# A new order of TensorE's side work inside a Mamba scan

## The diff under test

Five tables replace the fixed places of the shared pieces. Negative states, or those above 15, lie in the chunk before or behind. The w1 pieces go from states -2, 0, ... 12 to -4, -2, ... 10; the w3 pieces stay at -2, 0, ... 12; the w2 pieces go from -2, 0, ... 12 to -2, -1, 2, 3, 6, 7, 9, 10. ScalarE's copies of the w1 pieces go from 4, 6, ... 18 to 3, 5, ... 17. VectorE's last copy of a w2 pair goes from state 14 to 12. The fetches of weights stand at other places in SyncE's queue. On TensorE the front mean goes from state 6 to 4, the output product from 6 to 5, the first u products from 9 and 10 to 8 and 9, the second from 11 and 12 to 10 and 12. On ScalarE the row copy goes from state 8, behind the exponentials of the softplus, to state 7, ahead of them, and the copies of the output product and of the front mean go from 12 to 11.

```diff
--- before.py
+++ after.py
@@ -318,6 +318,13 @@
             return X[:, row, half * GT:(half + 1) * GT] if isinstance(row, int) else \
                 X[:, ds(row, 1), half * GT:(half + 1) * GT].rearrange("p a q -> p (a q)")
 
+        PIECE_AT = ((-4, -2, 0, 2, 4, 6, 8, 10), (-2, 0, 2, 4, 6, 8, 10, 12), (-2, -1, 2, 3, 6, 7, 9, 10))
+        FETCH_AT = ((0, 0, 1, 2, 3, 4, 6, 7), (0, 1, 2, 3, 4, 5, 7, 8), (0, 0, 2, 3, 4, 5, 6, 7))
+        H1_OUT = (3, 5, 7, 9, 11, 13, 15, 17)
+        GATED_AT = (0, 2, 4, 6, 8, 10, 12, 14)
+        Y_OUT = (6, 10, 14)
+        Y_LAST = 12
+
         def group_of(b, j):
 
             return 2 * b - 2 + j // GC
@@ -449,9 +456,10 @@
                     g, k = b * JC + j, j % 2
                     front = not (last and j == JC - 1)
 
-                    def weights(q):
-                        if not first and not (last and j == JC - 1 and q + WRING >= PH):
-                            next_piece(b, j, q)
+                    def weights(at):
+                        for q in range(PH):
+                            if FETCH_AT[j % GC][q] == at and not first and not (last and j == JC - 1 and q + WRING >= PH):
+                                next_piece(b, j, q)
                     if front:
                         store_c(g + 1, 1 - k, b * (JC // 2) + (j + 1) // 2)
                     weights(0)
@@ -472,6 +480,8 @@
                     if front:
                         store_dtu(g + 1, 1 - k, 0)
                         spread_dtu(g + 1, 1 - k, 0)
+                    weights(6)
+                    if front:
                         spread_dt(g + 1, 1 - k, 1)
                         store_dtu(g + 1, 1 - k, 1)
                     if first and j < 4:
@@ -482,8 +492,8 @@
                         sp.wait_ge(s_wsd, 16 * (2 * PH + 1))
                         for n in range(WRING):
                             load_piece(n)
-                    weights(6)
                     weights(7)
+                    weights(8)
                     if front:
                         spread_dtu(g + 1, 1 - k, 1)
             batches(sp, batch)
@@ -960,12 +970,11 @@
                             square(g + 2, f_cen, f_sq, cen, sq, f_var)
                         if not first:
                             G, phase = group_of(b, j), j % GC
-                            if phase == 0 and n >= 4 and n % 2 == 0:
-                                h1_copy(G, n // 2 - 2, E1)
-                            if phase == 1 and n in (0, 2):
-                                h1_copy(G, n // 2 + 6, E1)
-                            if phase == 2 and n in (6, 10, 14):
-                                y_to_x(G, b - 1, j // GC, (n - 6) // 4, E1)
+                            for q in range(PH):
+                                if phase == H1_OUT[q] // NS and n == H1_OUT[q] % NS:
+                                    h1_copy(G, q, E1)
+                            if phase == 2 and n in Y_OUT:
+                                y_to_x(G, b - 1, j // GC, Y_OUT.index(n), E1)
                         if n == 2:
                             if front:
                                 silu_u(g + 1, 1 - k)
@@ -973,14 +982,14 @@
                             if not first and j % GC == 1:
                                 shared_silu(group_of(b, j))
                             exp_and_ln()
-                        if late3 and n == 8:
-                            rows_copy(g - 3, 1 - k, M1)
                         if front and n == 4:
                             bc_hi(g + 1, 1 - k)
                         if front and n == 5:
                             abs_relu(g + 1, 1)
                         if front1 and n == 6:
                             front_rsqrt(g + 2)
+                        if late3 and n == 7:
+                            rows_copy(g - 3, 1 - k, M1)
                         if front and n == 7:
                             abs_relu(g + 1, 0)
                             exps(g + 1)
@@ -999,7 +1008,7 @@
                                 mean_copy(g - 2, mcp2, M1[:, STAT:STAT + CP], b_mean, b_mc, b_cen)
                         if late and n == 14:
                             square(g - 2, b_cen, b_sq, xn(lj), sq2, b_var)
-                        if n == 12:
+                        if n == 11:
                             if behind:
                                 out_copy(g - 1, bb, bj)
                             if front0:
@@ -1220,9 +1229,9 @@
                             gate_y(g - 1, 1 - k, 1)
                         if n == 11:
                             gate_y(g, k, 0)
-                        if not first and j % GC == 1 and n % 2 == 0:
-                            shared_gate(group_of(b, j), n // 2, E1)
-                        if not first and j % GC == 2 and n == 14:
+                        if not first and j % GC == 1 and n in GATED_AT:
+                            shared_gate(group_of(b, j), GATED_AT.index(n), E1)
+                        if not first and j % GC == 2 and n == Y_LAST:
                             v.wait_ge(e_ps, 3 * PH * group_of(b, j) + 3 * PH)
                             nv.tensor_copy(xgroup(b - 1, j // GC, RR - 1), E1).then_inc(e_y, 1)
                         v.wait_ge(m_dA, i + 1)
@@ -1690,25 +1699,27 @@
                             z_first(g + 1, 1 - k)
                         if front and n == 8:
                             z_second(g + 1, 1 - k)
-                        if n == 6:
+                        if n == 4 and front0:
+                            pe.wait_ge(f_abs, 2 * g + 4)
+                            mean_of(xchunk(b if j < JC - 3 else b + 1, (j + 3) % JC), f_mean, M0[:, STAT:STAT + CP])
+                        if n == 5 and behind:
                             after(pe, f_abs, 2 * g + 4 if front else 2 * NCH)
-                            if front0:
-                                mean_of(xchunk(b if j < JC - 3 else b + 1, (j + 3) % JC), f_mean, M0[:, STAT:STAT + CP])
-                            if behind:
-                                out_product(g - 1, bb, bj)
-                        if front1 and n in (9, 10):
-                            u_first(g + 2, k, n - 9)
-                        if front1 and n in (11, 12):
-                            u_second(g + 2, k, n - 11)
+                            out_product(g - 1, bb, bj)
+                        if front1 and n in (8, 9):
+                            u_first(g + 2, k, n - 8)
+                        if front1 and n in (10, 12):
+                            u_second(g + 2, k, (n - 10) // 2)
                         if front1 and n == 14:
                             projections(g + 2, k)
-                        if not first and n % 2 == 0 and n < 14:
-                            piece(group_of(b, j), b - 1, j // GC, j % GC, n // 2 + 1)
-                        if n == 14 and not (last if j == JC - 1 else first):
-                            if j == JC - 1:
-                                piece(group_of(b + 1, 0), b, 0, 0, 0)
-                            else:
-                                piece(group_of(b, j + 1), b - 1, (j + 1) // GC, (j + 1) % GC, 0)
+                        for q in range(PH):
+                            if not first and PIECE_AT[j % GC][q] == n:
+                                piece(group_of(b, j), b - 1, j // GC, j % GC, q)
+                        for q in range(PH):
+                            if PIECE_AT[(j + 1) % GC][q] == n - NS:
+                                if j == JC - 1 and not last:
+                                    piece(group_of(b + 1, 0), b, 0, 0, q)
+                                elif j < JC - 1 and not first:
+                                    piece(group_of(b, j + 1), b - 1, (j + 1) // GC, (j + 1) % GC, q)
             batches(pe, batch)
             L0, L1 = LGRP, LGRP + 1
             add_pair(NCH - 1, 1, NS - 1)
```

## The computation

```python
def _conv_ref(x, ...):            # a Mamba block, 2304 steps and a token in front
    u, z = split(seq @ in_proj_w.T)
    u = silu(causal_conv4(u) + conv_b)
    dt, Bm, Cm = split(u @ x_proj_w.T);  dt = softplus(dt @ dt_proj_w.T + dt_proj_b)
    A = -exp(A_log)
    def step(h, inputs):          # 256 inner channels, 16 states each
        h = exp(dt_t[:, :, None] * A) * h + (dt_t * u_t)[:, :, None] * B_t[:, None, :]
        return h, einsum('bdn,bn->bd', h, C_t)
    return ((ys + u * D) * silu(z)) @ out_proj_w.T

def _ffn_ref(t, ...):             # 8 experts, 2 of them per token, and one shared expert
    y = sum over the 2 chosen experts of  w * ((silu(t @ w1[e]) * (t @ w3[e])) @ w2[e])
    shared = (silu(t @ sw1) * (t @ sw3)) @ sw2
    return y + shared

x = x + _conv_ref(_ln_c(x), ...)  # x is (4, 512, 24, 24)
t = tokens(x)
out = from_tokens(t + _ffn_ref(_ln_t(t), ...))
```

## Where the time went without the edit

| | before |
|---|---|
| median of 2 runs | 2513.24 us |
| the profiled execution's own time | 2514.68 us |
| span of the trace | 2512.9 us |
| TensorE (PE) busy | 2163.7 us, 86% |
| VectorE (DVE) busy | 1300.5 us, 52% |
| ScalarE (ACT) busy | 1031.0 us, 41% |
| GpSimd (POOL) busy | 1220.7 us, 49% |
| mean granted TensorE clock | 0.908 |

### One profiled run, no edit

One profiled execution on the slowest core, in us unless ns is written; L12 is line 12 of the kernel. 1 busy time (PEld: TensorE's weight loads), 2 busy tenths in 40 slices (PEclk: granted clock), 3 DMA queues, 4 the chain that ended last, 5 costly groups with the idle time before them and its releaser, 6 DMA issues.

```text
span 2512.9 us, 30004 instructions
## 1 busy us (share of the span) xinstructions
PE 2163.7 (86%) x8124; PEld 1181.8 (47%) x8125; DVE 1300.5 (52%) x2051; ACT 1031.0 (41%) x2087; POOL 1220.7 (49%) x1133
## 2 busy tenths in 40 slices
PE   4577778888888888888877878999999999999995
PEld 3233435555555545555544653444444444444443
DVE  2499998887987888879887401111111111111112
ACT  2678777666666776766763110111111011111010
POOL 1598997787877777878865161111111111111110
PEclk7676788988988989989988999999999999999997
DMA  3555555444555454445552541131313223131116
GB/s 122 138 153 151 142 149 134 118 116 125 131 133 132 126 131 125 116 120 133 137 133 87 200 156 28 25 125 18 124 25 125 84 67 117 24 125 25 25 21 159
DMA packets 158600, 271.83 MB, mean 108 GB/s; under 512 B 18496, under 2 KB 105640, under 8 KB 155904
## 3 DMA queue, kind: packets, MB, share of 16 engines
q1 hardware_dynamic: 147264, 247.65, 34.8%
q0 software_dynamic: 11200, 22.63, 5.0%
HBM read 222.63 MB, written 51.79 MB: 109 GB/s over the span
## 4 chain that ended last, share of the span: by engine, by line
PE 55%; DVE 16%; issue 12%; ACT 6%; DMA 5%; POOL 4%; SPq 1%; DVEq 0%; POOLq 0%; ACTq 0%
PE pair L1773 20%; PE single L1785 12%; DVE WALL L1234 11%; PE pair L1533 5%; PE single L1451 3%; DMA u<-xrows,gix 3%; PE pair L1539 2%; PE single L1446 2%; POOL slots L718 2%; DVE pair L1215 2%; PE pair L1624 2%; ACT WALL L951 1%; POOL WALL L683 1%; PE single L1519 1%; PE single L1473 1%
## 5 line engine op out<-in xcount | busy, mean ns | idle before, releaser
L683 POOL TENSOR_TENSOR WALL<-WALL 128x768 f32<-128x768 f32 x384 | 695.4, 1815 | 179.6 <-DVE WALL L1234 124.8
L1234 DVE TENSOR_TENSOR_SCAN WALL<-WALL,carry,pair 128x384 f32<-128x384 f32 x640 | 611.2, 996 | 0.2
L1773 PE MATMUL pair<-WALL,zz 128*128 x1376 | 599.3, 593 | 1.8 <-ACT zz L1049 1.0
L951 ACT ACTIVATE WALL<-WALL,AnR 128x384 f32<-128x384 f32 x768 | 420.0, 607 | 77.7 <-DVE WALL L1234 67.4
L1773 PEld LDWEIGHTS pair<-WALL,zz 128*128 128x128 f32 x1376 | 258.7, 191 | 311.8 <-issue 311.8
L751 POOL DMA_INDIRECT yrows<-sp,aix x43 | 68.2, 1586 | 689.9 <-ACT sp L1061 637.6
L1363 DVE SCALAR_TENSOR_TENSOR sp<-XA,tab,pair 128x512 f32<-128x512 f32 x86 | 64.3, 747 | 591.6 <-ACT XA L1055 591.6
L1533 PE MATMUL pair<-XA,WALL 128*128 128x288 f32 x1024 | 306.2, 452 | 9.7 <-DVE XA L1171 9.7
L1785 PE MATMUL single<-WALL,sp 128*128 x688 | 303.1, 593 | 2.7 <-issue 1.5
L1055 ACT ACTIVATE XA<-pair 128x512 f32<-128x512 f32 x86 | 51.4, 597 | 578.8 <-PE pair L1773 578.8
L1533 PEld LDWEIGHTS pair<-XA,WALL 128*128 128x128 f32 x1024 | 214.9, 214 | 89.2 <-issue 19.8
(11 more groups left out here) (247 smaller groups left out, 2364.7 us busy)
## 6 DMA issues: line engine op xcount, KB each, us to landing
WALL<-dtd SPq DMA_DIRECT2D x384, 192.0 KB, 3.9
WALL<-in_L_ffn_w_dram SPq DMA_DIRECT2D x24, 2048.0 KB, 13.7
WALL<-wsd SPq DMA_DIRECT2D x144, 256.0 KB, 2.9
WALL<-crows SPq DMA_DIRECT2D x96, 192.0 KB, 3.8
dtd<-sp SPq DMA_DIRECT2D x96, 192.0 KB, 3.1
WALL<-wsd SPq DMA_DIRECT2D x16, 768.0 KB, 4.8
X<-in_x_dram SPq DMA_DIRECT2D x4, 1152.0 KB, 6.7
xrows<-rows SPq DMA_DIRECT2D x24, 192.0 KB, 2.1
```

Source lines behind the costliest of these rows:

```text
L683: pool.tensor_tensor(hC[m], hs[:, (NS * j + n) % HRING, :, :], Cs[k][:, n % NPH // 2, :].unsqueeze(1).to_broadcast([P, HALF, T]), ALU.mult ...
L951: a = nsc.activation(dA[(NS * j + n) % AHEAD][:, e, :], dtR[:, h * NQ + c + e, :], ACT.Exp, scale=AnR[:, c + e, h, q:q + 1])
L1234: scan = nv.tensor_tensor_scan(hs[:, m, e, :], dA[(NS * j + n) % AHEAD][:, e, :], dBu[e], init, ALU.mult, ALU.add)
L1773: last = mm(bank[2 * w + q][:, :], xT[k][:, r, :], WALL[:, ds(off + (w * RR * I + r * I + q * 512), 512)], start=(r == 0), stop=(r == RR - 1))
```

## Expected

The prediction took waits between nearly full VectorE and TensorE in 18 chunks as the bound, chiefly TensorE's crowded states 4 to 13. Gains in w1, w2 and w3 chunks summed to 27 us: 2513 to 2486 us, 2455 to 2512 in 8 of 10.

## Timing with the edit

Faster: a run takes 3.5% less time than it did.

The changed kernel takes 2425.49 us (median of 2 runs, 2425.38 to 2425.59), against 2513.24 us: a ratio of 0.9651, 95% interval 0.9609 to 0.9692. That is 88 us or 3.5% less; forecast were 27.

The account below looks back on a forecast made before the run.

Parts of the forecast that it names:

- The ceiling of 160 us: Later 18 chunks: each loses 7 to 11 us to waits between VectorE and TensorE, all the order can win.
- The step that failed first: w1 chunk, states 0 to 3: TensorE's idle 5.5 us read as waiting for VectorE.
- The forecast's other gap: w1 chunk, around states 0 to 3: TensorE idle 3.2 us, waiting for VectorE.
- The term that was left out: ScalarE's copies get one state more of slack, shortening waits mostly off the path; no us given.
- The crowded states: w1 chunk, states 4 to 13: TensorE works without a gap and holds VectorE back by 2 to 3 us.
- the forecast's sum: About 2 us for each of 6 w1 chunks, 1.5 per w2, 1 per w3: 27 us.
- its 3.1 us each: VectorE's step of two scans and two products; states 4 to 13 would last it some 28 us.
- The fixed total: TensorE's total stays, so the whole 160 us isn't expected.
- The output product and the mean: Output product leaves state 6 for less-queued state 5, evening the load by under 1 us; mean not mentioned.
- The pieces: w1 chunk: state 12's piece, about 2.1 us, leaves the full stretch; w2: five stay in states 4 to 12.
- The rival: Pieces need predecessors' ScalarE copies one state earlier, fetches move: 1.5 us stall per chunk, 2540 us; no separate chance given.

Follow-up runs that it names:

- the fastest order that was run: Changed kernel with w2 pieces back at their old places and w1 pieces at -2, -1, 0, 2, 5, 7, 8, 10: 2399.53 us, ratio 0.9538.

## Review

### Why the prediction was wrong

The main cause of the 88 us: in 17 of the 18 chunks with pieces, TensorE stood idle about 5 us (88.9 us over all 18) before the gate-logit products of state 4, because ScalarE's row copy (of the transposed rows out of PSUM), which those products wait for, stood behind the softplus exponentials, four operations and two table loads that took 5.9 us. The move of the row copy ahead of them took that wait away, and the mean and output products, moved to states 4 and 5, filled the second wait that then came to light. With the row copy alone moved the kernel took 2466.5 us; with the row copy and these two products 2421.3; with the row copy and all moved products, but no moved piece, 2413.8. With the mean, output and u products alone it took 2518.1, no change, and with everything but the row copy's move 2487.5.

- **What held.** The scan ends 89 us earlier, and the first image and the part behind the scan take what they took: the change acts in the 18 chunks behind the first image and nowhere else; VectorE's work is the floor of a chunk, and waits are all that an order can win. VectorE was busy 84% of the stretch from 400 to 1200 us, and is 93% after. The ceiling of 160 us wasn't passed: the fastest order that was run won 115.
- **The step that failed first.** The forecast read the 5.46 us gap before the gate-logit product as "waiting for VectorE", by the name in the row, and took it as given. The row names a releaser that had long been done: VectorE's product for state 4 ended at 723.54 us, TensorE started at 729.04. What the product needs is in the code, a wait for the row copy, which reads the PSUM tile that the product writes into, and ScalarE's timeline showed that copy ending 0.19 us before the product started. (The forecast's other gap, 3.21 us at state 0, has the right name: VectorE's product ended at 711.67 us, TensorE started at 711.79.) With the copy one state later the kernel took 2538.9 us, 25 more, and the idle time before these products rose from 165 to 195 us (400 to 1280 us, on matmuls and weight loads, so that each gap counts twice), half of it still under VectorE's name.
- **The term that was left out.** The forecast said that ScalarE's moves give slack "mostly off the path" and gave the row copy no term in the sum. It was worth 50 us alone (82.5 us of the wait gone, 33.5 us of the next one come) and 62 us within the change.
- **The crowded states.** The forecast took the gapless run of TensorE from 729 to 760 us as the limit. It was to a large part the backlog of the gap before it: with the row copy and the products moved and every piece at its old place, a w3 chunk took 47.7 to 48.0 us in place of 55.6, with no work taken out of those states. In the changed kernel w1 chunks are 3 to 5 us shorter, w3 chunks 3 to 6 and w2 chunks 7 to 9, where the forecast's sum had 2, 1 and 1.5. Its working had a slip as well: ten states at its 3.1 us each would last VectorE 31 us, not 28. VectorE's scans stand 2.74 us apart in the trace, which makes 27, so that the slip did no harm.
- **The fixed total.** The forecast kept TensorE's total as it was. The same matmuls took 38 us less busy time, as the clock was granted in full for more of the time.
- **The output product and the mean.** The forecast gave the output product's move under 1 us, for evening out the load, and the mean's nothing. Their worth is where they stand: ahead of the z products, in a wait of TensorE for ScalarE's mean copy. That idle time was 90 us (400 to 1280 us, each gap again counted twice) with the row copy alone moved, and 18 us with the two products moved too. Without the row copy's move they were worth nothing.
- **The pieces.** The forecast gave them most of its 27 us. Alone they won 54 us. About half of it is the wait for the row copy again, filled by a piece placed in front of state 4: with the w2 pieces alone moved the kernel took 2489.0 us, 26 less, and the wait of 5.3 us was gone in the w2 chunks and nearly unchanged elsewhere. The other 28 us came with the moved w1 pieces, though the wait stayed at 4.7 to 5.0 us in the w1 and w3 chunks; why isn't shown, as the w1 pieces were never moved alone. Beside the other two parts they lose: without them the kernel took 2413.8 us, with them 2425.5.
- **The rival.** The forecast's way to a slower kernel was a stall for ScalarE's copies of the pieces. It did come, 4.27 us before the fifth w1 piece: the copy that this piece waits for stands behind the same exponentials. It was outweighed; with that piece one state later the kernel took 2408.8 us.
- **Left open.** Why the moved products cost 25 us when the pieces are moved and the row copy isn't. Putting ScalarE's copies of the output product and the mean back to state 12 gave 5 us of it back.

The Trainium skill, in "PSUM — Partial Sum Buffer", section "Engine vs sequencer instructions", says "ScalarE/VectorE/GpSimdE queues are strict FIFO." The trace of the kernel before agrees for ScalarE: rows that were ready at 720.04 us were copied at 728.27, behind all that stood ahead of the copy.

### What to carry to other kernels

A stall's named releaser is a guess: look up in the code what the instruction waits for, and find that one producer on its own engine's timeline, above all when the name is "issue" or an engine that is ahead. Put the short copy that another engine waits for ahead of the long block, and move work that is ready into the wait that remains. Price the parts of a reordering together: here the moved products were worth 0, 53 or minus 25 us, depending on what else had moved, and the best kernel, 2399.5 us, kept old places for a part of what had moved.

### What the runs showed of the hardware

A stall of TensorE can cost more than its length. After the wait of 4.27 us one w1 piece of the changed kernel took 4.21 us, and the next, the same eight matmuls, 2.10:

```profile
707.66 2.10 PE L1542 MATMUL pair<-XA,WALL 128*128 128x288 f32 x8
```

The granted clock (third number from the end) of the two stretches, the slow piece and the one with the next piece:

```profile
699.40:703.50 4.10, 4.10 (x9) 2.62 (x9) 2.88 (x5) 2.21 (x7) 3.92 (x4) 0.50 0.00 0
704.00:712.00 8.00, 8.00 (x39) 4.46 (x33) 7.54 (x12) 4.67 (x15) 7.01 (x6) 0.98 0.73 174
```

So the slow piece ran at the lower of the clock's two levels, 1.2 GHz, and the next at the upper, 2.4 GHz. In the kernel before, the clock was 0.50 from 729.0 to 731.5 us, right behind the gap of 5.46 us, and 1.00 from 736 to 760. With fewer stalls the granted clock from 400 to 1200 us rose from 0.90 to 0.95, and the same 8124 matmuls kept TensorE busy for 2125.4 us in place of 2163.7. The Trainium skill says in "TensorE: Matmul & The Clock Gate", section "What's actually happening", that the gate follows how busy the engine has been; these rows agree.

A table load of ScalarE took 1.28 us, in every row shown here and in all 104 of the kernel before. The Trainium skill, in "ScalarE: Activation LUTs", section "Terms", gives about 2.7 us for it, and its section "What ACT_TABLE_LOAD costs" splits that into about 1.28 us for the load and about 1.38 for a drain. The trace agrees with the first and shows no second: the operation behind the load that ended at 723.95 us started at 723.96. The measurement decides, and two loads are 2.6 of the 5.9 us of the block.
